# Sums of gathered features moved from VectorE to ScalarE in a pairwise-interaction kernel

**Trace summary.** The page is one execution under the profiler, slowest core; times in us unless marked ns, Lnnn a source line. Parts: engine busy times, 40 slices in busy tenths (PEclk is TensorE's granted clock), DMA queues, the critical chain, the costliest instruction groups (busy, mean ns, idle before and its releaser), DMA issues.

```text
span 922.3 us, 11302 instructions
## 1 busy us (share of the span) xinstructions
PE 867.5 (94%) x4608; PEld 309.9 (34%) x4608; DVE 632.2 (69%) x580; ACT 69.3 (8%) x113; POOL 484.0 (52%) x518
## 2 busy tenths in 40 slices
PE   0269999989999999999999999999999999999999
PEld 0123333333333333333333333333333333333333
DVE  0147888868824888888852788888881588888850
ACT  0000000000011000100011000001001100000001
POOL 6777777757772677667770677777772300000000
PEclk9979999999999999999999999999999999999999
DMA  2254322211110111111110111111110000000000
GB/s 77 71 153 98 74 49 73 72 21 27 27 27 10 24 26 26 29 25 26 26 26 2 21 25 25 28 25 26 27 25 10 12 1 1 1 1 1 1 1 0
DMA packets 22475, 28.15 MB, mean 31 GB/s; under 512 B 10772, under 2 KB 11540, under 8 KB 22424
## 3 DMA queue, kind: packets, MB, share of 16 engines
q0 software_dynamic: 16384, 16.81, 9.9%
q1 hardware_dynamic: 6032, 10.62, 4.0%
q10 hardware_dynamic: 8, 0.01, 0.0%
HBM read 27.40 MB, written 0.01 MB: 30 GB/s over the span
## 4 chain that ended last, share of the span: by engine, by line
PE 91%; POOL 6%; issue 2%; DMA 0%; DVE 0%; ACT 0%; POOLq 0%; DVEq 0%
PE ps_t L304 50%; PE ps_z L317 25%; PE ps_t L333 8%; POOL x_rows L240 6%; PE ps_x L265 4%; PE ps_t L341 3%; PE ps_t L347 1%; DVE product L393 0%; PE ps_x L273 0%; DMA x_rows<-tbl,ids_sb 0%; DMA ids_sb<-ids 0%; DVE extra_sb L376 0%; ACT z_sb L419 0%; ACT h_sb L442 0%; POOL ident L249 0%
## 5 line engine op out<-in xcount | busy, mean ns | idle before, releaser
L393 DVE TENSOR_TENSOR product<-ps_t,x_sb 128x1024 f32<-128x1024 f32 x512 | 596.1, 1218 | 216.5 <-PE ps_t L304 216.3
L240 POOL DMA_INDIRECT x_rows<-tbl,ids_sb x512 | 483.3, 944 | 241.7 <-issue 161.8
L304 PE MATMUL ps_t<-x_sb,k_sb 64*128 64x512 f32 x2048 | 493.7, 612 | 0.0
L304 PEld LDWEIGHTS ps_t<-x_sb,k_sb 64*128 64x128 f32 x2048 | 183.7, 187 | 270.7 <-issue 156.5
L317 PE MATMUL ps_z<-product,selector 128*32 128x512 f32 x2048 | 247.4, 601 | 1.3 <-DVE product L393 1.3
L317 PEld LDWEIGHTS ps_z<-product,selector 128*32 128x32 f32 x2048 | 53.6, 109 | 174.4 <-issue 103.3
L265 PE MATMUL ps_x<-ident,x_rows 128*128 128x128 f32 x256 | 44.2, 298 | 49.4 <-DMA x_rows<-tbl,ids_sb 48.6
L415 ACT COPY x_sb<-ps_x 128x512 f32<-128x512 f32 x64 | 37.5, 586 | 518.7 <-PE ps_x L265 518.7
L376 DVE TENSOR_REDUCE extra_sb<-x_rows 128x8 f32<-128x512 f32 x64 | 43.2, 677 | 42.2 <-DMA x_rows<-tbl,ids_sb 42.2
L333 PE MATMUL ps_t<-z_sb,w_sb 128*128 128x512 f32 x160 | 70.5, 597 | 0.0
L265 PEld LDWEIGHTS ps_x<-ident,x_rows 128*128 128x128 f32 x256 | 28.3, 146 | 97.8 <-issue 44.7
(11 more groups left out here) (12 smaller groups left out, 4.3 us busy)
## 6 DMA issues: line engine op xcount, KB each, us to landing
k_sb<-kg SPq DMA_DIRECT2D x16, 512.0 KB, 3.7
x_rows<-tbl,ids_sb POOLq DMA_INDIRECT x512
w_sb<-w SPq DMA_DIRECT2D x1, 1280.0 KB, 8.4
w_sb<-w SPq DMA_DIRECT2D x1, 512.0 KB, 9.0
ids_sb<-ids SPq DMA_DIRECT2D x1, 192.0 KB, 4.7
extra_sb<-dense SPq DMA_DIRECT2D x4, 32.0 KB
ids_sb<-ids SPq DMA_DIRECT2D x1, 64.0 KB, 2.0
y<-h_sb ACTq DMA_DIRECT2D x4, 2.0 KB
```

The costliest lines, as they stand in the source:

```text
L240: nc.gpsimd.indirect_dma_start(x_rows[:, g % GSLOTS, t, at:at + D], None, tables[f], bass.IndirectOffsetOnAxis(ap=ids_sb[:, c, n:n + 1], a ...
L304: ins = pe.matmul(ps_t[:, bank + side, :], k_sb[rows, u, :], x_sb[rows, (c * ROWS + left // 2) % XSLOTS, :], start=True, stop=True)
L393: dve.tensor_tensor(product[:, g % PSLOTS, :, :], ps_t[:, bank:bank + 2, :], right, ALU.mult).then_inc(product_ready, 1)
```

**Starting point.**

- time, median of 3 runs: 925.93 us (923.98 to 925.96)
- the profiled execution: 924.03 us, span 922.3 us
- mean granted TensorE clock: 0.991
- PE busy: 867.5 us (94%)
- VectorE (DVE) busy: 632.2 us (69%)
- ScalarE (ACT) busy: 69.3 us (8%)
- GpSimd (POOL) busy: 484.0 us (52%)

**Reference program.**

```python
e = jnp.stack([tbl_f[ids[:, f]] for f in range(32)], axis=1)   # (2048, 32, 64), gathered rows
II, JJ = np.triu_indices(32, k=1)                              # 496 pairs
z = jnp.sum(e, axis=-1)                                        # (2048, 32): the sums of this study
outer = jnp.einsum('bpd,pde,bpe->bp', e[:, II], kernels, e[:, JJ])
h = jnp.concatenate([z, outer, dense_ctx], axis=1)             # 32 + 496 + 16 columns
h = jnp.maximum(h @ W_top1 + b_top1, 0.0)                      # 512
h = jnp.maximum(h @ W_top2 + b_top2, 0.0)                      # 256
y = h @ W_top3                                                 # 1
```

**Patch.** For each row, one VectorE reduction of 128x512 values to 128x8 is taken out. ScalarE makes eight activations instead, each of 128x64 values, which write a copy to a scratch tile `z_terms` and their sum through the accumulator to one column of `extra_sb`. They follow the copy of the same row in ScalarE's order. `z_summed` is raised by the last of the eight. ScalarE's other waits are unchanged.

```diff
@@ -156,6 +156,7 @@
+        z_terms = sb("z_terms", [P, TILES, 2, D])
@@ -366,15 +367,6 @@
         @block.vector
         def _(dve):
-            def sum_z(g):
-                c, m = divmod(g, ROWS)
-                dve.wait_ge(gathered[g % GSLOTS], 32 * TILES * (g // GSLOTS + 1))
-                if m == 0 and c >= 2:
-                    dve.wait_ge(extra_turned, c - 1)
-                rows = x_rows[:, g % GSLOTS, :, :].rearrange("p t (f d) -> p t f d", d=D)
-                at = DENSE + 2 * m
-                dve.tensor_reduce(extra_sb[:, c % 2, :, at:at + 2], rows, AXIS.X, ALU.add).then_inc(z_summed, 1)
-
@@ -400,9 +392,7 @@
             for event in ORDER:
-                if event[0] == "sum z":
-                    sum_z(event[1])
-                elif event[0] == "unit":
+                if event[0] == "unit":
                     multiply(event[1])
@@ -413,6 +403,22 @@
+            def sum_z(g):
+                c, m = divmod(g, ROWS)
+                act.wait_ge(gathered[g % GSLOTS], 32 * TILES * (g // GSLOTS + 1))
+                if g == 0:
+                    act.wait_ge(extra_zeroed, 1)
+                else:
+                    act.wait_ge(z_summed, g)
+                if m == 0 and c >= 2:
+                    act.wait_ge(extra_turned, c - 1)
+                for t in range(TILES):
+                    for f in range(2):
+                        at = DENSE + 2 * m + f
+                        ins = act.activation(z_terms[:, t, f, :], x_rows[:, g % GSLOTS, t, f * D:(f + 1) * D], ACT.Copy,
+                                             accum_out=extra_sb[:, c % 2, t, at:at + 1])
+                ins.then_inc(z_summed, 1)
@@ -446,6 +452,8 @@
                 if event[0] == "turn":
                     copy_x(event[1])
+                elif event[0] == "sum z":
+                    sum_z(event[1])
```

**Predicted.** TensorE was taken to bound the kernel where the change acts. From 925.9 us, added waits of 4.7 us at the four chunk ends, less some 0.5 us given back by VectorE, made 930.1 us, range 926.0 to 934.5.

**Outcome.** Run time stayed within half a per cent, up by 0.35%.

| | before | after |
|---|---|---|
| time, median of 8 runs each | 924.97 us (923.74 to 926.07) | 928.19 us (926.71 to 930.91) |
| ratio, 95% interval | | 1.0035 (1.002 to 1.005) |
| span of the profiled execution | 922.3 us | 925.0 us |
| DVE busy | 632.2 us | 596.5 us |
| ACT busy | 69.3 us | 191.6 us |

The kernel became slower by 3.2 us, 0.35%. Both sets of runs are spread in groups (of the eight before, four took 923.7 to 924.0 us and four 925.9 to 926.1), so a median can fall between two groups; the profiled executions, 924.03 us before and 926.71 after, are both at the fast end.

What follows compares the result with a forecast made beforehand.

Steps and rivals of the forecast that it cites:

- VectorE's reductions were off the path: On VectorE, all chunks: the 64 lost reductions, 0.68 us each, don't hold TensorE, which waits only 1.3 us for products.
- about 1 us at most: On TensorE's path: the most that taking out VectorE's 64 reductions gives back; some 0.5 us was counted.
- the 1.9 us of waiting there: End of chunk 0: the turn of extra_sb starts at 200.63 us, already 1.9 us late by VectorE's queue.
- A slack of 1.2 us before the sums cost anything: Chunk ends, ScalarE's copy to turn of extra_sb: eight new activations have 1.2 to 1.3 us before they cost anything.
- The eight sums, estimated at 2.4 us: ScalarE, last row of a chunk: eight activations of 0.3 us each with the accumulator, 2.4 us.
- the 4.7 us of added waits: TensorE at the four chunk ends: 1.1 us more in chunk 0, 1.2 us at each other, together 4.7 us.
- The 0.5 us booked for VectorE: On TensorE's path: some 0.5 us given back by VectorE's lost reductions, taken off the 4.7 us.
- The strongest way to be wrong: Chunk ends: activations of 0.15 us or less end within 1.2 us, time stays 925.9 us; chance of same 0.35.
- Elsewhere ScalarE has room: Away from chunk ends: rows follow each other some 10 us apart, so 2.4 us more on ScalarE fit in.

**Why the prediction was right, and where its sizes were off.**

The forecast was slower, 930.1 us in a range of 926.0 to 934.5, a loss of 4.2 us; measured were 928.19 us against 924.97 before, a loss of 3.2 us.

**The main cause.** TensorE turns the finished sums of a chunk (the turn of `extra_sb`) four times in the kernel, and each time it now waits for the last row's eight sums on ScalarE. From the chunk's last turn of gathered rows to that turn it took 2.50 to 2.58 us before and takes 3.29 to 3.30 us after. That is 0.72 to 0.80 us at each of the four places and 3.1 us in all, against 3.2 us in the medians. With only the last row of each chunk summed on VectorE again, and 60 of 64 rows still on ScalarE, the kernel ran at 0.9999 of before (0.9984 to 1.0014). That shows the cause: the 32 activations of the four last rows make the loss, and the 480 others cost nothing. Not shown is whether falls of TensorE's clock add to the difference of the medians; in the two profiled executions they cost nearly the same (1.64 us before, 1.5 after).

**VectorE's reductions were off the path: right.** They were judged worthless to remove because TensorE waited only 1.3 us in total for VectorE's products. That wait is 1.3 us after the change as well, and the kernel with 60 of the 64 reductions off VectorE gained nothing, in the time or between any two turns. The "about 1 us at most" given back there, booked as 0.5 us, was too much: apart from the 1.3 us for products, the only place where VectorE's queue held TensorE was the end of chunk 0, and there ScalarE's sums came later still. Nor were the 1.9 us of waiting there, read as VectorE's lateness, all of its making: without any sums TensorE still waits 0.8 us for ScalarE's copy. Without sums that place is 1.16 us shorter, so something could be had there, though not by this change.

**A slack of 1.2 us before the sums cost anything: right.** It was read as the time from the end of ScalarE's copy of the last row to the turn of `extra_sb`, 765.32 to 766.54 us in chunk 3. Chunks 1 and 2, taken to be like it, are (stretches of 2.51 and 2.50 us before). What it left out is 0.1 us from the end of the last sum to the turn.

**The eight sums, estimated at 2.4 us: mis-sized.** One sum was taken as 0.3 us. It is an activation of 0.24 us and a read of the accumulator of 0.19 us, but they overlap. A new sum starts every 0.24 us, and the eight end 1.92 us after the copy of the row (767.23 to 769.15 in chunk 3). In place of the 4.7 us of added waits (1.1 us in chunk 0 and 1.2 us in each other) stand 3.1 us, so this term was 1.6 us too high: 4 x 0.48 us for the sums themselves, less some 0.1 us at each place for the step to the turn. The 0.5 us booked for VectorE didn't come, which made up for a part. The forecast also started from 925.9 us, the median of three runs, where eight runs give 925.0; that 0.9 us is the scatter of the runs, chance and no reading of the trace. The three add up to 1.6 + 0.9 - 0.5 = 2.0 us, against 1.9 us between 930.1 and 928.2.

**The strongest way to be wrong: it did not occur.** It needed 0.15 us or less per sum, so that all eight end within the 1.2 us. The Trainium skill (ScalarE: Activation LUTs, What ACT_TABLE_LOAD costs) gives 186 ns plus 0.833 ns an element for such an activation, 239 ns for 64 elements, and the trace agrees with 243 ns (median). It also says that activations in a row overlap by about 93 ns, which is an estimate of 1.2 us for eight. Here the pitch is 0.24 us instead, and eight take 1.9 us. One more instruction stands between two activations, the read of the accumulator (189 ns), which the page doesn't price. That this read makes the difference between hardly any loss and the one measured fits the trace, but it is argued: activations without it were not run.

**Elsewhere ScalarE has room: right.** Rows were said to follow each other some 10 us apart; by TensorE's turns they are 4 to 36 us apart, mostly 9 to 13. Summing every row twice, 3.9 us a row, lengthened the four stretches (by 1.90 us each, 7.6 us in all) and otherwise cost only what came with falls of TensorE's clock (5.5 us); in between the distance to the changed kernel stayed the same within 0.01 us. GpSimd's gathers waited 77 us for the slots before (47.6 for the sums and 29.1 for the turns) and 78 us after (73.6 and 4.6); TensorE's wait for gathers stayed at 48 us.

**What to carry to other kernels.**

Work moved off a busy engine is worth nothing if that engine isn't the one that the bottleneck waits for. It costs at the few places where the bottleneck waits for the moved work's last piece: find these places, measure the slack before each, and compare it with the latency of the whole last piece, not with an engine's average load (ScalarE went from 8% to 21% busy, harmlessly). If the move is wanted for another reason, leave the last piece where it is fast, or put other work of the bottleneck in front of the place; both were shown here, the first at no loss and the second, by its trace, with 1.65 us of 2.4 us won back. A longer pause of the bottleneck can cost more than itself: with every row summed twice, and so 1.9 us more of it at each place, the kernel lost 7.6 us there and 5.5 us more where TensorE's clock fell.

**What the runs showed of the hardware.**

- An activation that also sums its row is two instructions. For 128x64 they take 243 and 189 ns, a new pair starts every 0.24 us, and eight end 1.92 us after the copy ahead of them; one VectorE reduction of the same 128x512 takes 0.68 us.
- A pause of TensorE of 2.6 us, in a stretch where it was otherwise busy without gap, was followed by a fall of its clock to the lower level (granted clock 0.50) in chunks 1 and 3 of the kernel that sums every row twice, and not in chunk 2. A fall in chunks 1 and 3 cost 1.6 us. Pauses of 0.7 us, in chunks 1 to 3 of the changed kernel, were followed by none.
- At the end of chunk 0 two pauses follow each other. After 1.9 and 0.8 us the clock fell in the profiled execution of before (1.64 us lost) and not in that of the kernel with the last row of each chunk summed on VectorE, which has the same pauses. After 2.6 and 0.8 us it fell in the changed kernel (1.5 us lost), after 4.5 and 0.8 us in the one that sums every row twice, and after 0.8 and 0.8 us, without sums, it did not.
